# A field-interaction network (DLRM tower) on one core: where the gathers of a round stand among GpSimd's subtractions

## The chip, the cores and the metric

The kernel runs on 1 core of one Trainium2 chip. The metric is the device time of one execution in microseconds; the time shown is the median of several runs.

## The reference

For 512 samples, 32 embedding tables give one row of 16 numbers each. These go through three layers of feature crossing (a product of every field with every field of the layer before, then a 128-row linear map and a relu), are summed over the 16 numbers, joined with 16 dense features and passed through a small dense network.

```python
e = jnp.stack([tbl_0[ids[:, 0]], ..., tbl_31[ids[:, 31]]], axis=1)      # (512, 32, 16)
for i in range(n_layers):                                               # 3 layers, x0 = h = e at first
    z = (x0[:, :, None, :] * h[:, None, :, :]).reshape(B, F * G, E)
    y = jax.nn.relu(jnp.einsum('oc,bce->boe', Ws[i], z) + bs[i][None, :, None])
    if i != n_layers - 1:
        half = y.shape[1] // 2
        x_keep, h = (y[:, :half, :], y[:, half:, :])
    else:
        x_keep, h = (y, y)
    xs.append(x_keep)
z = jnp.sum(jnp.concatenate(xs, axis=1), axis=2)                        # (512, 256)
h = jnp.concatenate([z, dense_ctx], axis=1)
h = jnp.maximum(h @ W_top1 + b_top1, 0.0)
h = jnp.maximum(h @ W_top2 + b_top2, 0.0)
y = h @ W_top3
```

## The kernel before

The 512 samples are cut into 16 tiles of 32 samples; with the 16 numbers of an embedding a tile has 512 columns. A program of its own for each engine walks through the same list PLACES: rounds r = -1 to 18, each with 18 places. PATTERN says which layer has an item (a group of the crossing product, two chunks of 128 rows) at a place: layer 0 for tile r + 1, layer 1 for tile r, layer 2 for tile r - 1. In a full round places 0 and 1 belong to layer 0, places 2, 3, 4, 6, 8, 10, 12 and 14 to layer 1 (groups 0 to 7), and places 5, 7, 9, 11, 13, 15, 16 and 17 to layer 2 (groups 0 to 7). Round 0 has a shorter pattern.

An item goes through the engines like this:

- VectorE makes the product z (L496). For layer 0 its inputs are xs and xy, both in SBUF; for layers 1 and 2 they are xb in SBUF and h in PSUM. The product of layer 0's remaining rows is xy<-xy (L501), its later subtraction zrest (L506).
- Groups 1, 4 and 7 of layers 1 and 2, and all of layer 0, are multiplied whole by TensorE (L593). The other groups are split: ScalarE rounds z to zh (L410), TensorE multiplies zh by two parts of the weights (L586, L587), and the difference zl = z - zh is multiplied too (L605), two items later or at the last group of the tile.
- The difference is made by VectorE for groups 0, 3 and 6 of layer 2 (L511), and by GpSimd for the rest (L387). GpSimd's subtractions thus stand at places 2, 4, 6, 9, 10, 12 and 15, in order for groups (1,0), (1,2), (1,3), (2,2), (1,5), (1,6), (2,5), where (layer, group).
- ScalarE also applies the relus: of layer 0 at place 15, of layer 1 at place 0 of the next round (h by L433, keep by L437), of layer 2 at place 3 two rounds on (L426). VectorE sums what is kept (L519, L527).
- The dense network's products (L619, L622, L638, L644, L657) come once for four tiles, the first time in round 4.

GpSimd also issues the gathers (L380): eight indirect DMAs for a tile, each reading one column of idx, into one of four slots of xg. The gathers of tiles 0 to 2 stand ahead of the rounds; the eight of tile r + 3 are placed in rounds 0 to 12 at the places of GATHER_AT. The first of a tile waits until the tile four before it has been stored from its slot. At a place with a gather and a subtraction, the gather comes first. SyncE's queue waits for the eight gathers of a tile, stores it in DRAM (L293 to L298), and reads it back in three arrangements: xy (L303), xs (L308) and xb (L334).

Each engine's instructions run in the order written, and wait for one another on semaphores.

Of the kernel before, what the change touches and what calls it, by code (L numbers as in the profile page):

```python
# [51 lines left out]
LAST_DENSE_FIRST_AT = (1, 11)  # L52
MLP_AT = ((2, 12), (2, 16), (3, 3))
MLP_RELU_AT = ((2, 16), (3, 2), (3, 8))
GATHER_AT = (2, 4, 6, 8, 10, 12, 14, 16)


def is_split(layer, g):
# [12 lines left out]
def item_at(r, place):  # L71

    pattern = pattern_of(r)
    if place >= len(pattern):
        return None
    layer = pattern[place]
    t = r + (1, 0, -1)[layer]
    return (layer, t, order_of(layer, t)[pattern[:place].count(layer)]) if 0 <= t < TILES else None
# [94 lines left out]
def cin_tower(nc, t_, out):  # L173
    with ExitStack() as ctx:
# [201 lines left out]
        def _(pool):  # L376
            def gather(t, i):
                if i == 0 and t >= X_SLOTS:
                    pool.wait_ge(s_xx, 64 * (t - X_SLOTS + 1))
                pool.indirect_dma_start(  # L380
                    xg[:, t % X_SLOTS, i * E:(i + 1) * E], None, t_["table"],
                    bass.IndirectOffsetOnAxis(ap=idx[:, t * GATHERS + i:t * GATHERS + i + 1].bitcast(U32), axis=0)
                ).then_inc(s_xg[t % X_SLOTS], 16)
# [12 lines left out]
            for r, place in PLACES:  # L396
                if place in GATHER_AT and 0 <= r < TILES - 3:
                    gather(r + 3, GATHER_AT.index(place))
                item = item_at(r, place)
# [354 lines left out]
```

## Time and profile before

| | us |
|---|---|
| median of 3 runs | 516.28 |
| these runs | 513.92, 516.28, 517.63 |
| the profiled execution's own time | 518.59 |
| its span, first to last instruction | 516.80 |
| TensorE busy | 481.0 (93%) |
| VectorE busy | 438.8 (85%) |
| GpSimd busy | 404.6 (78%) |
| ScalarE busy | 260.1 (50%) |

The mean granted TensorE clock is 0.993 of full speed. The durations in the rows come from the profiled execution. PE is TensorE, DVE VectorE, ACT ScalarE, POOL GpSimd, SP SyncE; L with a number is a line of the kernel. An engine's busy time counts its instructions' durations; matmuls overlap one another, so that a row's duration is longer than its share of the sequence, and the difference of two starts tells more. What stands in brackets behind a row is the idle time ahead of it and what ended it.

### The profile page before, as it was taken

How to read it: one execution, taken by the hardware profiler on the slowest of the kernel's cores; microseconds unless marked ns; L12 is line 12 of the kernel's file. 1: busy time of each engine (PE TensorE's matmuls, PEld its weight loads, DVE VectorE, ACT ScalarE, POOL GpSimd, SP SyncE). 2: the span in 40 equal slices, each digit the busy share in tenths (PEclk: the TensorE clock that was granted, in tenths of full speed). 3: DMA queues.
4: the chain of work that ended last, by engine and by line, in shares of the span. 5: the costliest groups of instructions: out<-in, count | busy, mean ns of one | idle time of the engine just before them, and what ended most of it. 6: DMA issues, size and time to landing. Idle time of an engine off the chain costs nothing.

```text
span 516.8 us, 5149 instructions
## 1 busy us (share of the span) xinstructions
PE 481.0 (93%) x1678; PEld 304.0 (59%) x1678; DVE 438.8 (85%) x412; ACT 260.1 (50%) x316; POOL 404.6 (78%) x241
## 2 busy tenths in 40 slices
PE   0488899999999999999999999999999999999996
PEld 0144365655665666566666666566666667566664
DVE  0378798989899898989898998989899997987981
ACT  1142546455645637555556636555555636555441
POOL 5878498998989898988989898888989673746650
PEclk9998999999999999999999999999999999999998
DMA  7678967756656575747656565746656464350000
GB/s 277 196 288 258 397 216 278 240 224 216 224 162 239 181 249 191 266 186 233 245 153 225 173 241 192 264 187 230 221 160 252 177 228 163 126 200 0 1 1 0
DMA packets 35757, 102.86 MB, mean 199 GB/s; under 512 B 6001, under 2 KB 18545, under 8 KB 27410
## 3 DMA queue, kind: packets, MB, share of 16 engines
q1 hardware_dynamic: 31138, 100.78, 54.0%
q0 software_dynamic: 4096, 1.06, 2.6%
q10 hardware_dynamic: 496, 0.69, 0.4%
q8 instruction: 13, 0.21, 0.2%
q14 instruction: 14, 0.11, 0.1%
HBM read 97.26 MB, written 5.24 MB: 198 GB/s over the span
## 4 chain that ended last, share of the span: by engine, by line
PE 67%; POOL 3%; DVE 1%; ACT 1%; issue 1%; DVEq 0%; ACTq 0%
PE y L593 31%; PE y L605 11%; PE y L586 11%; PE y L587 10%; POOL zl L387 2%; DVE z L496 1%; PE top L644 1%; PE top L622 1%; POOL xg L380 1%; PE top L638 1%; PE top L619 1%; PE y L611 0%; ACT zh L410 0%; PE y L650 0%; PE h L650 0%
## 5 line engine op out<-in xcount | busy, mean ns | idle before, releaser
L387 POOL TENSOR_TENSOR zl<-z,zh 128x1024 fp32r<-128x1024 f32 x108 | 258.4, 2397 | 69.3 <-ACT zh L410 68.1
L496 DVE TENSOR_TENSOR z<-xb,h 128x1024 f32<-128x1024 f32 x209 | 247.1, 1215 | 5.9 <-ACT h L433 3.4
L593 PE MATMUL y<-z,w_whole 128*128 128x512 f32 x512 | 239.5, 595 | 4.6 <-DVE z L496 3.8
L410 ACT ACTIVATE zh<-z 128x1024 fp32r<-128x1024 f32 x113 | 119.6, 1058 | 141.0 <-DVE z L496 135.2
L380 POOL DMA_INDIRECT xg<-in_table,idx x128 | 145.5, 1137 | 26.6 <-issue 24.7
L593 PEld LDWEIGHTS y<-z,w_whole 128*128 128x128 f32 x512 | 96.3, 190 | 84.8 <-issue 70.8
L586 PE MATMUL y<-zh,w_hi 128*128 128x512 f32 x320 | 133.0, 416 | 4.3 <-ACT zh L410 4.3
L605 PE MATMUL y<-zl,w_hi 128*128 128x512 f32 x320 | 130.0, 496 | 3.2 <-POOL zl L387 3.2
L587 PE MATMUL y<-zh,w_lo 128*128 128x512 f32 x320 | 125.4, 392 | 0.0
L605 PEld LDWEIGHTS y<-zl,w_hi 128*128 128x128 f32 x320 | 60.4, 190 | 49.6 <-issue 37.9
L511 DVE TENSOR_TENSOR zl<-z_psum,zh 128x1024 fp32r<-128x1024 f32 x47 | 57.5, 1224 | 31.2 <-ACT zh L410 31.0
L586 PEld LDWEIGHTS y<-zh,w_hi 128*128 128x128 f32 x320 | 60.1, 188 | 26.7 <-issue 10.0
L587 PEld LDWEIGHTS y<-zh,w_lo 128*128 128x128 f32 x320 | 60.1, 188 | 16.2 <-issue 3.8
L496 DVE TENSOR_TENSOR z_psum<-xb,h 128x1024 f32<-128x1024 f32 x47 | 57.5, 1224 | 0.3 <-ACT h L433 0.3
L433 ACT ACTIVATE h<-y,bias 64x512 f32<-64x512 f32 x64 | 41.7, 651 | 28.9 <-PE y L605 24.8
L410 ACT ACTIVATE zh<-z_psum 128x1024 fp32r<-128x1024 f32 x47 | 47.9, 1019 | 4.7 <-PE y L605 2.1
L496 DVE TENSOR_TENSOR z<-xs,xy 128x1024 f32<-128x1024 f32 x32 | 41.9, 1340 | 9.8 <-DMA xs<-xx 9.7
L416 ACT ACTIVATE zrest<-xy 128x512 fp32r<-128x512 f32 x16 | 10.1, 630 | 33.7 <-DVE xy L501 33.6
L664 PE MATMUL top<-w_whole 128*128 128x512 f32 x14 | 8.1, 725 | 19.4 <-DMA xx<-xg 19.4
L437 ACT ACTIVATE keep<-y,bias 64x512 f32<-64x512 f32 x32 | 21.9, 683 | 0.8
L426 ACT ACTIVATE keep<-y,bias 128x512 f32<-128x512 f32 x16 | 11.0, 688 | 19.2 <-PE y L605 19.0
L664 PEld LDWEIGHTS top<-w_whole 128*128 128x128 f32 x14 | 3.2, 239 | 22.9 <-DVE w_rest L551 19.4
(48 smaller groups left out, 133.7 us busy)
## 6 DMA issues: line engine op xcount, KB each, us to landing
xb<-xx SPq DMA_DIRECT2D x64, 1024.0 KB, 5.2
xs<-xx SPq DMA_DIRECT2D x31, 512.0 KB, 5.4
xy<-xx SPq DMA_DIRECT2D x32, 256.0 KB, 4.5
xx<-xg SPq DMA_DIRECT2D x31, 128.0 KB
xg<-in_table,idx POOLq DMA_INDIRECT x128, 4.0
z<-in_w_split SPq DMA_DIRECT2D x1, 1280.0 KB, 6.7
wt<-in_wt SPq DMA_DIRECT2D x2, 512.0 KB
xx<-xg SPq DMA_DIRECT2D x31, 32.0 KB
```

The lines of the kernel that those rows point to most:

```text
L380: pool.indirect_dma_start(xg[:, t % X_SLOTS, i * E:(i + 1) * E], None, t_["table"], bass.IndirectOffsetOnAxis(ap=idx[:, t * GATHERS + i:t ...
L387: pool.tensor_tensor(zl_of(layer, t, g), z_of(layer, t, g), zh_of(layer, t, g).bitcast(F32), ALU.subtract).then_inc(s_zl_pool, 1)
L410: act.activation(zh_of(layer, t, g), z_of(layer, t, g), ACT.Copy).then_inc(s_zh, 1)
L433: act.activation(h[layer + 1][half, :], y[layer][passed, :], ACT.Relu, bias=bias[passed, layer:layer + 1]).then_inc(s_h[layer + 1], 1)
L437: act.activation(keep01[kept, t % KEEP01_SLOTS, :], y[layer][kept, :], ACT.Relu, bias=bias[kept, layer:layer + 1]).then_inc(s_keep[layer], 1)
L496: dve.tensor_tensor(z_of(layer, t, g), many, one.unsqueeze(1).broadcast_to([P, GC, N]), ALU.mult).then_inc(s_z, 1)
L511: dve.tensor_tensor(zl_of(layer, t, g), z_of(layer, t, g), zh_of(layer, t, g).bitcast(F32), ALU.subtract).then_inc(s_zl_dve, 1)
L586: pe.matmul(acc, w_hi[:, n, j, :], zs[:, j, :], start=opens and j == 0, stop=False)
L587: pe.matmul(acc, w_lo[:, n, j, :], zs[:, j, :], start=False, stop=False)
L593: step = pe.matmul(acc, w_whole[:, n, j, :], zs[:, j, :], start=opens and j == 0, stop=ends and j == GC - 1)
L605: step = pe.matmul(y[layer][:, :], w_hi[:, n, j, :], zs[:, j, :], start=False, stop=ends and j == GC - 1)
L664: pe.matmul(top[:, :], w_whole[:, 0, 0, :], w_whole[:, 0:2, :, :].rearrange("p g c n -> p (g c n)"), start=True, stop=True)
```

## The change

One number of the list of places changes. Index i of the list is the place of gather i of the tile.

```diff
-GATHER_AT = (2, 4, 6, 8, 10, 12, 14, 16)
+GATHER_AT = (0, 2, 4, 6, 8, 12, 14, 16)
```

GpSimd's order within a round, G for a gather and S with the place for a subtraction:

```
before      G S2 G S4 G S6 G S9 G S10 G S12 G S15 G
after     G G S2 G S4 G S6 G S9   S10 G S12 G S15 G
```

With the last gather of the round before, two gathers stand ahead of S2 before the change and three after it.

## Rows read from the trace of the kernel before

**Rows 1.** Busy time in stretches of 30 us, by engine, with TensorE's clock

```profile
130.00:160.00 30.00, 29.26 (x100) 18.45 (x99) 28.11 (x28) 16.82 (x20) 27.02 (x16) 1.00 0.61 207
...
190.00:220.00 30.00, 30.00 (x119) 19.69 (x118) 28.11 (x27) 17.79 (x26) 26.98 (x17) 1.00 0.65 225
```

**Rows 2.** Waits of TensorE from 60 us on: us in total, times, longest

```profile
PE y L605 <- POOL zl L387: 3.2, 4, 1.1
```

**Rows 3.** Timeline of TensorE, rounds 3 and 4: start, duration, instruction

```profile
135.19 0.73 PE L605 MATMUL y<-zl,w_hi 128*128 128x512 f32 x2 [0.74 <-POOL zl L387]
...
141.04 0.40 PE L586 MATMUL y<-zh,w_hi 128*128 128x512 f32 x1
...
147.65 0.79 PE L586 MATMUL y<-zh,w_hi 128*128 128x512 f32 x1
...
163.94 0.73 PE L605 MATMUL y<-zl,w_hi 128*128 128x512 f32 x2 [0.72 <-POOL zl L387]
```

**Rows 4.** The chain that ended last, in order of time: start, duration, what

```profile
169.97 0.89 PE top L619 x8
170.86 1.08 PE top L622 x8
...
253.56 1.72 PE y L593 x4
...
281.32 1.72 PE y L593 x4
```

**Rows 5.** Timeline of GpSimd in rounds 1, 3 and 4

```profile
82.30 2.42 POOL L387 TENSOR_TENSOR zl<-z,zh 128x1024 fp32r<-128x1024 f32 x1
...
129.17 2.42 POOL L387 TENSOR_TENSOR zl<-z,zh 128x1024 fp32r<-128x1024 f32 x1
...
132.72 2.42 POOL L387 TENSOR_TENSOR zl<-z,zh 128x1024 fp32r<-128x1024 f32 x1
...
139.81 2.41 POOL L387 TENSOR_TENSOR zl<-z,zh 128x1024 fp32r<-128x1024 f32 x1
142.38 1.76 POOL L380 DMA_INDIRECT xg<-in_table,idx  x1 [0.16 <-issue]
144.45 1.42 POOL L380 DMA_INDIRECT xg<-in_table,idx  x1 [0.30 <-issue]
147.35 2.39 POOL L387 TENSOR_TENSOR zl<-z,zh 128x1024 fp32r<-128x1024 f32 x1 [1.49 <-ACT zh L410]
```

**Rows 6.** Timeline of VectorE, at the heads of four rounds

```profile
83.69 3.25 DVE L496 TENSOR_TENSOR z<-xs,xy 128x1024 f32<-128x1024 f32 x2
...
112.96 2.71 DVE L496 TENSOR_TENSOR z<-xs,xy 128x1024 f32<-128x1024 f32 x2
...
140.56 1.22 DVE L511 TENSOR_TENSOR zl<-z_psum,zh 128x1024 fp32r<-128x1024 f32 x1 [1.83 <-ACT zh L410]
141.70 2.75 DVE L496 TENSOR_TENSOR z<-xs,xy 128x1024 f32<-128x1024 f32 x2
...
344.51 2.35 DVE L496 TENSOR_TENSOR z<-xs,xy 128x1024 f32<-128x1024 f32 x2
```

**Rows 7.** Timeline of ScalarE, end of round 3 and head of round 4

```profile
139.52 1.00 ACT L410 ACTIVATE zh<-z_psum 128x1024 fp32r<-128x1024 f32 x1
...
146.22 1.06 ACT L410 ACTIVATE zh<-z 128x1024 fp32r<-128x1024 f32 x1 [0.50 <-DVE z L496]
```

**Rows 8.** All gathers: duration in ns, least, median and most

```profile
L380 POOL DMA_INDIRECT xg<-in_table,idx x128: 940/958/2943, 4.0 to 403.0; - x128
```

**Rows 9.** Timeline of all engines, 28 to 30 us

```profile
28.61 0.94 POOL L380 DMA_INDIRECT xg<-in_table,idx  x1 [0.31 <-issue]
28.78 0.69 DVE L506 TENSOR_TENSOR zrest<-xy,zrest 64x512 fp32r<-64x512 f32 x1 [0.70 <-ACT zrest L416]
```

**Rows 10.** Timeline of all engines, at the start of round 1

```profile
59.96 1.06 ACT L410 ACTIVATE zh<-z 128x1024 fp32r<-128x1024 f32 x1 [2.26 <-DVE z L496]
...
61.16 0.47 PE L586 MATMUL y<-zh,w_hi 128*128 128x512 f32 x1 [2.52 <-ACT zh L410]
```

## The prediction, made before the changed kernel was run

> **What bounds the kernel now.** I read the busy time by stretch first. From 130 to 160 us TensorE is busy for 29.26 of 30 us, from 190 to 220 us for 30.00 of 30 [rows 1], and so in the stretches behind until the last tile. So there are two regimes, and the change can only shorten the first one, or break the second one. Next came the waits of TensorE: of all that it waits for from 60 us on, the largest part is GpSimd's subtraction, four times, 3.2 us [rows 2]. The timeline of TensorE puts these four at one place, once in each of rounds 1 to 4: it is place 12, the lower product (L605) of group 5 of layer 1. Two of them stand in the rows, at 135.19 and 163.94 us, 28.75 us apart [rows 3]. In a later round without dense products, TensorE comes by the same place every 27.76 us (253.56 to 281.32) [rows 4]. So each early round costs TensorE 28.75 - 27.76 = 0.99 us of lost time, and the last loss is in round 4; behind it stands nothing but TensorE's own work up to the last tile.
>
> I call GpSimd's seven subtractions of a round by their places: S2, S4, S6, S9, S10, S12, S15. S10 runs from 132.72 to 135.14 us, and TensorE starts 0.05 us later [rows 3, 5]: that wait is a true release. S10 had its rounded input long before; it stood behind S9 and a gather.
>
> Why are the early rounds 28.75 us apart and not less? VectorE has only one pause in a round, 1.83 us ahead of its subtraction at 140.56, for ScalarE's rounding of group (2,6), which ends at 139.52 + 1.00 = 140.52 [rows 6, 7]. ScalarE gets to that rounding after the relu of layer 0. This ring of VectorE and ScalarE has neither TensorE nor GpSimd in it, with one exception, and the change touches it. At the head of the round VectorE makes two products z<-xs,xy, the only z whose two inputs both lie in SBUF (for the others h is in PSUM). Undisturbed the pair takes 2.35 us (344.51). It took 3.25 us at 83.69, 2.71 at 112.96, 2.75 at 141.70 [rows 6]. What differs is S15 of the round before: at 82.30 + 2.42 = 84.72 and at 139.81 + 2.41 = 142.22 us it still ran for 1.03 and 0.52 us after VectorE's pair had started [rows 5]. The stretch of the pair is 0.90 and 0.40 us, each time the overlap less 0.12. I read it as VectorE held by GpSimd until its subtraction is over.
>
> The Trainium skill has the same mechanism, in SBUF — State Buffer, "Who interferes with whom": a VectorE instruction with two SBUF inputs and a GpSimd instruction that reads SBUF share a port, and the one that starts first keeps the other out. The trace agrees by these 0.90 and 0.40 us.
>
> **The change part by part.** Eight gathers a round before and after, the same indices in the same order; only their places in GpSimd's queue differ.
>
> *Removed, between S9 and S10.* S9 ends at 129.17 + 2.42 = 131.59, S10 begins at 132.72 [rows 5]. The gather with its issue is worth 1.13 us. S10, S12 and S15 all move up by it; their inputs are rounded early enough. This holds in rounds 1 to 12.
>
> *Added, at the round's head.* Two gathers stand there now (142.38 for 1.76 us, 144.45 for 1.42 us, 0.30 us apart), then 1.48 us of idle time until S2 at 147.35, which waits for ScalarE's rounding that ends at 146.22 + 1.06 = 147.28 [rows 5, 7]. Their normal duration is 0.96 us [rows 8]; I take the excess for the wait behind VectorE's products of two SBUF inputs. After the change S15 ends at 141.09, 0.61 us before VectorE's pair begins. The first gather runs from 141.25 for some 0.95 us; the second begins at 142.5 inside VectorE's first product (141.70 to about 142.83) and ends about 0.95 us behind that, 143.8; the third, from 144.1, is like the second of today, 1.42 us, and ends at 145.5. S2 would then be free about as long before its input as today, for the whole run has moved up by 1.13 us and its first gather lost its stretch. Bounds for the third gather: 0.94 us, and 2.94 us, the longest of all 128 [rows 8]; even that ends at 147.0. So S2 stays where its input puts it, and I book the addition at nothing. Its cover is ScalarE's rounding of the first product of layer 1; without it S2, S4, S6 and S9, queued behind, would each be late by the excess.
>
> *What VectorE gets back.* S15 no longer overlaps the pair: 0.90 us at 83.69, 2.71 - 2.35 = 0.36 at 112.96, 0.40 at 141.70 [rows 6]. That makes 1.26 us up to the end of round 3 and 1.66 us in round 4. One question is open: the first gather now starts before VectorE's pair and runs into it. The nearest row says that this costs nothing: at 28.78 VectorE's two-input zrest took 0.69 us, its usual time, while a gather that began at 28.61 was running [rows 9].
>
> *SyncE's queue and the DMAs.* The store of a tile waits for its eighth gather, which now starts 1.13 us earlier; so stores and the loads behind them come no later, and the tile is used two rounds on. The first gather of a tile carries a wait, for the stores of four tiles before; those were issued rounds ago. If it did hold, two gathers and all subtractions would stand behind it.
>
> **The sum.** With S10 1.13 us earlier, what is late next for TensorE? Place 16, the rounded product of group (2,6): ScalarE ends it at 140.52 and TensorE starts on it at 141.04 [rows 3, 7], a slack of 0.52, less some 0.14 us from a rounding's end to TensorE's start (59.96 + 1.06 = 61.02, then 61.16) [rows 10], so 0.38. At that place TensorE can be earlier than today by 0.38 plus what VectorE has gained, 1.26: 1.64 us. In round 4 the rounded product of (1,0) is ready 0.37 us ahead of TensorE's 147.65 [rows 3, 7], which allows 0.23 + 1.66 = 1.89, no tighter. Then TensorE no longer waits at S10 of round 4: another 0.99 us, if S10 allows 1.13 + 1.66 = 2.79 against the 1.64 + 0.99 = 2.63 wanted; it does. At place 16 of round 4 the first dense products stand ahead (0.89 + 1.08 us) [rows 4], so nothing binds there, and from here TensorE's own work sets the end. The gain is 2.6 us. The profiled execution took 518.59 us, its span 516.80; it would become 516.0. The runs shown have the median 516.28, 2.3 us below the profiled one, so I forecast 516.28 - 2.6 = 513.7 us, 0.5% less.
>
> Bounds: if VectorE gains nothing, TensorE is capped by S10's own 1.13 us (the (1,0) rounding would allow 0.23 + 0.99 = 1.22): 1.1 us. If all of TensorE's early idle time went, it would be 3.2 us plus about 0.25 for each of four restarts (0.99 lost where the profile counts some 0.74), 4.2 us. So 512.1 to 515.2.
>
> **Rivals.**
> 1. *The gathers hold VectorE in S15's place.* The first gather starts 0.45 us before VectorE's pair and lasts 0.95; were VectorE to wait for its end, 0.50 - 0.12 = 0.38 us would come back, as much as the 0.36 and 0.40 won. Only the 0.90 at 83.69 would be kept: there S15 would end at 83.59 and the gather begin at 83.75, behind VectorE's start. Caps: round 4's (1,0) 0.23 + 0.90 = 1.13, plus 0.99, 2.1 us: 514.2 us. For it: GpSimd's subtraction does hold VectorE. Against it: the 0.69 us at 28.78. The skill's rule in the section named above, that the first to start keeps the port for its whole instruction, would give this result.
> 2. *A gain without VectorE, or none.* TensorE's wait is only handed on, to S12 or to a rounding; 0 to 1.1 us, 515.2 to 516.3 us. For it: the slacks around are small, 0.37 and 0.52 us. Against it: the stretch of the pair follows S15 in each row.
> 3. *Slower: the run of three gathers makes GpSimd the bound.* GpSimd's own round is 28.75 less 1.48 idle, 27.27 us. Take off the moved gather, 1.13, and the stretch of the first, 1.76 - 0.95 = 0.81; if the second and the third took the longest duration, 2.94 us, add 2.94 - 1.42 = 1.52 and 0.30 + 2.94 = 3.24: 30.1 us, 1.3 us over the 28.75 of now, in 11 rounds: up to 14 us, 530 us. It decides from where the run at the head is longer than about 5.9 us, 1.48 more than the 4.4 (141.1 to 145.5) that I work out. For it: gathers do stretch beside VectorE. Against it: VectorE has only three such instructions in a row here, the pair of 2.35 us and the small product xy behind it (L501), too little to hold two gathers for 2 us each.
> 4. *The change does not do what it says:* the wait of the tile's first gather holds the round's head. It would cost what the stores lag; among the waits of the trace no gather waits for a store.
>
> **How the numbers follow.** Forecast 0.58, rival 1 0.13, rival 2 0.20, rival 3 with rival 4 0.05, and 0.04 for a gain that I don't see. A change of under 1% (5.2 us) can't be told from none in this kernel, whose runs lie 3.7 us apart unchanged. The bounds give 512.1 to 516.3; the spread of the runs shown (2.4 below, 1.4 above the median) widens this by about 1.3 on either side, to 510.8 to 517.4. Faster by over 1% would need more than all of TensorE's idle time before round 5: 0.04. Slower by over 1%: rivals 3 and 4, 0.05. The rest, 0.91, is within 1%.
>
> **What would show it.** S9 to S10 2.4 us apart; three gathers in a row at the head and still over 1 us of idle time before S2; the pair of z<-xs,xy at the head back at 2.35 us in every round; early rounds 28.35 us apart in place of 28.75; TensorE's waits for the subtraction nearly gone, with short ones for the rounding of (2,6) in their place; TensorE's idle time 2.6 us less. The prediction is wrong if S2's idle time is gone, if that pair is still 2.7 us long (rival 1), or if TensorE idles anywhere after 165 us.

## The result

The changed kernel takes 514.85 us (median of 22 runs, 512.58 to 516.15), the kernel before beside it 517.5 us (22 runs, 513.92 to 519.98). The ratio is 0.9952, 95% interval 0.9939 to 0.9965: 0.48% faster, 2.5 us, where 2.6 us were forecast. It is clear of noise and yet within 1%. The three runs that were known ahead lay a little low: the median of before is 517.5 us with more of them, so the time itself came out at 514.85 us in place of 513.7.

The span of the profiled execution fell by more, from 516.80 to 513.0 us. That number has to be taken apart before it is used. I cut both executions at three points: the start of S2 in round 1, the first dense product (L619, round 4), and the last tile's first L638. The marks of the kernel before:

```profile
61.10 2.39 POOL L387 TENSOR_TENSOR zl<-z,zh 128x1024 fp32r<-128x1024 f32 x1 [7.58 <-ACT zh L410]
...
169.80 1.05 PE L619 MATMUL top<-sum,wt 128*128 128x128 f32 x8
...
508.79 0.49 PE L638 MATMUL top<-sum,wt 128*128 128x128 f32 x2 [1.50 <-DVE sum L527]
```

and of the changed kernel, whose first L619 stands further down:

```profile
59.77 2.38 POOL L387 TENSOR_TENSOR zl<-z,zh 128x1024 fp32r<-128x1024 f32 x1 [6.55 <-ACT zh L410]
...
504.89 0.49 PE L638 MATMUL top<-sum,wt 128*128 128x128 f32 x2 [1.50 <-DVE sum L527]
```

| us | before | after | difference |
|---|---|---|---|
| start to S2 of round 1 | 61.10 | 59.77 | -1.33 |
| S2 of round 1 to first L619 | 108.70 | 106.14 | -2.56 |
| first L619 to L638 of the last tile | 338.99 | 338.98 | 0.0 |
| L638 to the last L657 | 5.51 | 5.63 | +0.1 |

The first row can't be read as the change: only one more gather is issued before S2 of round 1, and experiments 1 to 4 scatter here from 59.82 to 63.29 us. The second row is the change. The third is the same to a hundredth of a microsecond: from round 4 on TensorE's own work sets the time, with two waits at the last tile, 0.78 us for a relu and the 1.50 us above, that both kernels have.

Busy time after, in the stretches of [rows 1]; the last line of [rows 1] has its counterpart in the same 30.00 of 30 us:

```profile
130.00:160.00 30.00, 29.65 (x102) 18.78 (x101) 28.11 (x28) 16.15 (x19) 26.71 (x17) 1.00 0.67 228
...
190.00:220.00 30.00, 30.00 (x118) 19.40 (x117) 28.11 (x27) 18.52 (x26) 26.86 (x16) 1.00 0.59 207
```

The waits of TensorE after, from 60 us on. The line of [rows 2], the subtraction, is gone altogether; the rounding stands first. 1.8 us of it is the start of round 1, as before (there 2.5):

```profile
PE y L586 <- ACT zh L410: 2.6, 3, 1.8
```

TensorE's timeline after, against [rows 3]: the two new waits, both at place 16, the rounded product of (2,6), in rounds 2 and 3, and the first dense product, the mark used above:

```profile
109.66 0.50 PE L586 MATMUL y<-zh,w_hi 128*128 128x512 f32 x1 [0.40 <-ACT zh L410]
...
138.03 0.50 PE L586 MATMUL y<-zh,w_hi 128*128 128x512 f32 x1 [0.35 <-ACT zh L410]
...
165.91 1.05 PE L619 MATMUL top<-sum,wt 128*128 128x128 f32 x8
```

GpSimd's timeline after, against [rows 5]. S9 and S10 are now one line ("x2", 4.78 us for two); at the head stand three gathers, and S2 has the same idle time before it as it had with two (1.48 us here, 1.49 in [rows 5]):

```profile
107.66 2.41 POOL L387 TENSOR_TENSOR zl<-z,zh 128x1024 fp32r<-128x1024 f32 x1
110.23 0.96 POOL L380 DMA_INDIRECT xg<-in_table,idx  x1 [0.16 <-issue]
111.50 1.31 POOL L380 DMA_INDIRECT xg<-in_table,idx  x1 [0.30 <-issue]
113.11 1.43 POOL L380 DMA_INDIRECT xg<-in_table,idx  x1 [0.30 <-issue]
116.03 2.38 POOL L387 TENSOR_TENSOR zl<-z,zh 128x1024 fp32r<-128x1024 f32 x1 [1.48 <-ACT zh L410]
...
126.63 4.78 POOL L387 TENSOR_TENSOR zl<-z,zh 128x1024 fp32r<-128x1024 f32 x2
...
144.40 2.38 POOL L387 TENSOR_TENSOR zl<-z,zh 128x1024 fp32r<-128x1024 f32 x1 [1.48 <-ACT zh L410]
```

S2 to S2 is 28.37 us (116.03 to 144.40), where it was 28.7 to 28.8. In what follows, the head of a round is the part of it around S2, where the gathers stand in a row, the pair is VectorE's two products z<-xs,xy there, and its stretch is what it takes over 2.35 us. VectorE's timeline after, against [rows 6]: S15 ends at 110.07, before the pair begins, and the pair takes 2.35 us, although a gather is running from 110.23 to 111.19. Only at the head of round 2 is a small stretch left, 2.40 us; there a gather started 0.01 us after the pair:

```profile
82.35 2.40 DVE L496 TENSOR_TENSOR z<-xs,xy 128x1024 f32<-128x1024 f32 x2
...
110.78 2.35 DVE L496 TENSOR_TENSOR z<-xs,xy 128x1024 f32<-128x1024 f32 x2
...
139.15 2.35 DVE L496 TENSOR_TENSOR z<-xs,xy 128x1024 f32<-128x1024 f32 x2
```

### The profile page after: what moved, and what is told of

Its sections match the earlier page's. It is cut to its first block, busy times and chain, and to the rows that moved or that the text cites. A ratio compares the mean times of both kernels' runs of the same rounds, so it can differ in the third digit from the quotient of the medians.

```text
span 513.0 us, 5149 instructions
## 1 busy us (share of the span) xinstructions
PE 481.8 (94%) x1678; PEld 304.6 (59%) x1678; DVE 434.8 (85%) x412; ACT 259.6 (51%) x316; POOL 397.6 (77%) x241
## 3 DMA queue, kind: packets, MB, share of 16 engines
q0 software_dynamic: 4096, 1.06, 2.4%
## 4 chain that ended last, share of the span: by engine, by line
PE 86%; POOL 5%; DMA 4%; issue 2%; ACT 2%; SPq 1%; DVE 0%; DVEq 0%; ACTq 0%
PE y L593 39%; PE y L586 14%; PE y L587 14%; PE y L605 14%; POOL xg L380 5%; DMA xb<-xx 2%; DMA xg<-in_table,idx 1%; PE top L644 1%; PE top L622 1%; PE top L638 1%; DMA xx<-xg 1%; PE y L611 1%; PE top L619 1%; ACT zh L410 1%; ACT h L433 0%
## 5 line engine op out<-in xcount | busy, mean ns | idle before, releaser
L380 POOL DMA_INDIRECT xg<-in_table,idx x128 | 139.3, 1088 | 28.3 <-issue 26.4
L496 DVE TENSOR_TENSOR z<-xs,xy 128x1024 f32<-128x1024 f32 x32 | 37.9, 1219 | 8.0 <-DMA xs<-xx 8.0
L664 PE MATMUL top<-w_whole 128*128 128x512 f32 x14 | 9.4, 826 | 19.5 <-DMA xx<-xg 19.5
L416 ACT ACTIVATE zrest<-xy 128x512 fp32r<-128x512 f32 x16 | 10.1, 630 | 30.9 <-DVE xy L501 30.7
```

The costliest lines, as they stand in the source:

```text
L380: pool.indirect_dma_start(xg[:, t % X_SLOTS, i * E:(i + 1) * E], None, t_["table"], bass.IndirectOffsetOnAxis(ap=idx[:, t * GATHERS + i:t ...
L496: dve.tensor_tensor(z_of(layer, t, g), many, one.unsqueeze(1).broadcast_to([P, GC, N]), ALU.mult).then_inc(s_z, 1)
L664: pe.matmul(top[:, :], w_whole[:, 0, 0, :], w_whole[:, 0:2, :, :].rearrange("p g c n -> p (g c n)"), start=True, stop=True)
```

## The experiments

All are the kernel before or the changed one with a line or two altered; the cuts show the lines that differ. Each was timed in five rounds against the kernel before on the same chip. "Segment" is the second row of the table above, S2 of round 1 to the first L619; in the kernel before it is 108.70 us. It leaves out the scatter at both ends of the program. One disturbance falls into it: in runs 3, 4, 5 and 7 TensorE's clock was at the lower of its two levels for some 3 us just behind S2 of round 1. From 60 to 64 us the granted clock was 0.57 to 0.66 of full speed there, and 1.00 in the other six profiled executions. Run 3, the clock third from the end:

```profile
60.00:64.00 4.00, 3.66 (x7) 2.04 (x8) 4.00 (x4) 1.87 (x3) 3.55 (x3) 0.62 1.01 410
```

TensorE falls behind by 1.0 to 1.3 us: from S2 to the whole product of (1,7) in round 1 it takes 19.44 us in run 3, 18.17 in the changed kernel. In runs 3, 4 and 5 it waits for another engine again later (at 161.52, 166.57 and 139.19 us), so the lag was made up, and their segments can be used. In run 7 it is not; see there.

**1. The same stream, one gather on.** The change does two things: in GpSimd's stream one gather moves, and within a tile the gathers 0 to 4 are issued one step earlier, since index i of the list is gather i. This run issues all eight gathers of a tile one step earlier and leaves the stream as it was.

```diff
-GATHER_AT = (2, 4, 6, 8, 10, 12, 14, 16)
+GATHER_AT = (0, 2, 4, 6, 8, 10, 12, 14)
```

> All gathers one place forward, the last one of a tile moves from place 16 to the front of the round: GpSimd's order of gathers and subtractions is the same as before the change (two gathers at the head, one between S9 and S10), only each gather belongs one step earlier to its tile, so that a tile is stored some us sooner. Theory (the gain comes from when S10 and S15 run): no change, within 0.1%. Rival (the gain of the change comes from the tile's earlier store and loads): 0.5% faster, as the change was.

Measured: ratio 0.9993, interval 0.9973 to 1.0013. Segment 108.77 us. TensorE waits for the subtraction four times as before (3.3 us). So the earlier store of the tile is worth nothing that can be measured.

**2. S10 alone.**

```diff
-GATHER_AT = (2, 4, 6, 8, 10, 12, 14, 16)
+GATHER_AT = (2, 4, 6, 8, 11, 12, 14, 16)
```

> The gather between S9 and S10 stands behind S10 in place of the head of the round; S10 comes 1.13 us earlier, S12 and S15 not at all. Theory: VectorE's pair z<-xs,xy keeps its stretch (2.7 us), VectorE gains nothing, TensorE gains S10's 1.13 us and no more: 1.1 us, 0.2% faster; early rounds stay 28.75 us apart. Rival 1 (the whole gain is TensorE's wait for S10): 2.5 us, 0.5% faster. Rival 2 (the whole gain is VectorE's): no change.

Measured: ratio 0.9979, interval 0.9960 to 0.9997, 1.1 us; the segment, 108.11 us, is only 0.59 us shorter. VectorE's pair kept its stretch (2.77 and 2.80 us in rounds 3 and 4) and S2 to S2 stayed at 28.8 us. The direction and the order of size are the theory's, but the trace shows a limit that was not in the expectation. GpSimd and then TensorE in round 4 of this kernel:

```profile
156.81 4.79 POOL L387 TENSOR_TENSOR zl<-z,zh 128x1024 fp32r<-128x1024 f32 x2
161.76 0.95 POOL L380 DMA_INDIRECT xg<-in_table,idx  x1 [0.16 <-issue]
163.02 0.94 POOL L380 DMA_INDIRECT xg<-in_table,idx  x1 [0.30 <-issue]
163.97 2.38 POOL L387 TENSOR_TENSOR zl<-z,zh 128x1024 fp32r<-128x1024 f32 x1
```

```profile
164.45 1.88 PE L593 MATMUL y<-z,w_whole 128*128 128x512 f32 x4
166.41 0.74 PE L605 MATMUL y<-zl,w_hi 128*128 128x512 f32 x2
```

S12, which this kernel does not move, ends at 166.35, and TensorE's lower product of (1,6) starts at 166.41, 1.96 us after the item ahead of it, where without a wait it is 1.31 (before: 166.70 to 168.01). In the kernel before S12 ended at 165.03 + 2.38 = 167.41, 0.60 us ahead of TensorE's 168.01: that slack is the whole gain. The wait was handed on to the next subtraction. The change moves S12 along with S10 and so escapes it.

**3. S15 alone.**

```diff
-GATHER_AT = (2, 4, 6, 8, 10, 12, 14, 16)
+GATHER_AT = (0, 2, 4, 6, 8, 10, 12, 16)
```

> The gather between S12 and S15 moves to the head of the round, where three then stand; S15 comes 1.13 us earlier, the gather between S9 and S10 stays. Theory: the pair z<-xs,xy takes 2.35 us at every head, early rounds are 28.35 us apart, TensorE still waits for S10 in each, and gains what VectorE has gained by round 4: 1.7 us, 0.3% faster. Rival 1 (all from S10): no change. Rival 2 (all VectorE's): 2.5 us, 0.5% faster.

Measured: ratio 0.9973, interval 0.9951 to 0.9995, 1.4 us; segment 107.09 us, 1.61 us shorter (1.66 expected). The pair takes 2.35 us (2.38 at the head of round 2), and TensorE still meets S10, in rounds 3 and 4, for a smaller wait; VectorE, then TensorE:

```profile
139.63 2.35 DVE L496 TENSOR_TENSOR z<-xs,xy 128x1024 f32<-128x1024 f32 x2
```

```profile
133.13 0.73 PE L605 MATMUL y<-zl,w_hi 128*128 128x512 f32 x2 [0.35 <-POOL zl L387]
...
161.52 0.73 PE L605 MATMUL y<-zl,w_hi 128*128 128x512 f32 x2 [0.36 <-POOL zl L387]
```

This is the larger half of the change, and it comes from a step that never waits for anything in the list of waits: VectorE's instruction is only longer. By their times alone runs 2 and 3 can't be told apart, as the intervals overlap; the segments and the rows tell them apart. Run alone the two parts give 0.59 and 1.61 us, together 2.56. The remaining 0.36 us needs both; that it is S12's earlier end fits run 2, but was not run by itself.

**4. S15 later: the suspected cost doubled and more.**

```diff
-GATHER_AT = (2, 4, 6, 8, 10, 12, 14, 16)
+GATHER_AT = (2, 4, 6, 8, 10, 12, 13, 14)
```

> Double the suspected cost: one gather moves from the head of the round to between S12 and S15, so that S15 ends 1.13 us later; S10 is where it was, GpSimd's work is the same. Theory: VectorE's pair is held for 0.40 + 1.13 us, the pair takes about 3.9 us, the ring of VectorE, ScalarE and now GpSimd takes 28.75 + 1.15 = 29.9 us a round, more than TensorE's mean of 29.2 over four rounds, so that all rounds with gathers are bound by it: about 4 us in rounds 1 to 4 and 0.7 us in each of 8 more, 9 to 10 us, 1.8% slower. Rival (the stretch of the pair costs nothing, VectorE has slack): no change.

Measured: ratio 1.0167, interval 1.0138 to 1.0195, 8.6 us slower. The same instructions on every engine, S10 in the same place behind S2, and the time is 1.7% longer. GpSimd's S15 of round 3, the gather behind it and the next S2, then VectorE's pair:

```profile
142.46 2.37 POOL L387 TENSOR_TENSOR zl<-z,zh 128x1024 fp32r<-128x1024 f32 x1
144.99 1.77 POOL L380 DMA_INDIRECT xg<-in_table,idx  x1 [0.16 <-issue]
149.96 2.39 POOL L387 TENSOR_TENSOR zl<-z,zh 128x1024 fp32r<-128x1024 f32 x1 [3.20 <-ACT zh L410]
```

```profile
143.11 3.95 DVE L496 TENSOR_TENSOR z<-xs,xy 128x1024 f32<-128x1024 f32 x2
```

S15 ends at 144.83, 1.72 us after the pair began; the pair is 1.60 us longer than 2.35. That is again the overlap less 0.12, now at four times the size. S2 to S2 is 29.98 us (119.98 to 149.96), and GpSimd idles for 3.20 us of each round: it is not short of time, its last subtraction only lies in VectorE's way. The segment is 3.7 us longer, and the stretch behind it, which is 338.98 or 338.99 us in the other profiled executions of this study, is 345.44: now TensorE idles in later rounds too (29.02 of 30 us busy from 250 to 280 us). The two make 10.1 us, where 9 to 10 were expected; the times show less, in the profiled execution because its ends came out shorter (60.05 us up to S2 of round 1 and 4.12 us behind L638, against 61.10 and 5.51).

**5. Five gathers in a row.**

```diff
-GATHER_AT = (2, 4, 6, 8, 10, 12, 14, 16)
+GATHER_AT = (0, 1, 2, 8, 12, 14, 16, 17)
```

> Five gathers in a row at the head of the round, none behind S2, S4 and S9 (only S6, S10 and S12 have one behind them). Theory: the head's gap grows by 1.13 us with each gather taken out from between subtractions, and an added gather costs 1.24 to 1.43 us of it, so that S2 still has 0.8 us or more of idle time before its input and GpSimd ends no round later: as fast as the changed kernel, 0.5% under the kernel before. Rival (the run of gathers becomes the bound): S2's idle time gone, slower than the changed kernel by 1% or more.

Measured: ratio 0.9940, interval 0.9920 to 0.9960, the same as the changed kernel beside it (0.9939, run 8); segment 106.07 us. The time came out as expected, a step under it didn't. GpSimd at the head of round 4:

```profile
139.09 0.96 POOL L380 DMA_INDIRECT xg<-in_table,idx  x1 [0.16 <-issue]
140.36 1.98 POOL L380 DMA_INDIRECT xg<-in_table,idx  x1 [0.30 <-issue]
142.65 1.43 POOL L380 DMA_INDIRECT xg<-in_table,idx  x1 [0.30 <-issue]
144.38 0.94 POOL L380 DMA_INDIRECT xg<-in_table,idx  x1 [0.30 <-issue]
145.63 0.94 POOL L380 DMA_INDIRECT xg<-in_table,idx  x1 [0.30 <-issue]
146.59 7.10 POOL L387 TENSOR_TENSOR zl<-z,zh 128x1024 fp32r<-128x1024 f32 x3
```

S2's idle time is gone: its input was rounded at 144.43 + 1.06 = 145.49, and it starts at 146.59, 1.1 us late. I had let the head's gap grow with each gather taken out; but with none behind S2 and S4 the subtractions soon run into their own roundings (GpSimd idles 0.7 us ahead of S9 in each round), so that, counted from S2 of round 1, S15 of round 3 comes only 0.74 us sooner than in the changed kernel (136.54 - 60.99 = 75.55 against 136.06 - 59.77 = 76.29), where I had counted on 2.26. S2 ends at about 148.9 all the same, and TensorE asks for its result only at 150.10; S4 follows without a gather between. A run of gathers at the head that is 1.1 us too long still costs nothing here.

**6. The rounding of (2,6) ahead of the relu**, on the changed kernel.

```diff
 def relu0_due(r, place):
     t = r + 1
-    return t if 0 <= t < TILES and place == place_of_last(1, r) + 1 else None
+    return t if 0 <= t < TILES and place == place_of_last(1, r) + 2 else None
```

> The changed kernel, with ScalarE's relu of layer 0 one place later, so that the rounding of (2,6) stands ahead of it. Theory (after the change the ring of VectorE and ScalarE with its pause of 1.83 us is what is left in the early rounds): VectorE's pause goes, its pair then meets S15 again, and the ring goes over GpSimd at about 22.5 + 5.1 = 27.6 us a round, under TensorE's 27.76; TensorE's waits of 0.40 and 0.35 us for the rounding go: 0.7 to 0.9 us under the changed kernel, 0.65% under the kernel before. Rival (ring not in VectorE and ScalarE): as the changed kernel.

Measured: ratio 0.9928, interval 0.9904 to 0.9952, against 0.9939 of the changed kernel in the same runs; the medians are 514.26 and 515.04 us. The difference, 0.8 us, is as expected, but the intervals overlap. In the profile it is clearer: segment 104.54 us, 1.60 less than the changed kernel. VectorE and GpSimd of this kernel, end of round 3 and head of round 4:

```profile
136.11 1.23 DVE L511 TENSOR_TENSOR zl<-z_psum,zh 128x1024 fp32r<-128x1024 f32 x1
137.25 3.41 DVE L496 TENSOR_TENSOR z<-xs,xy 128x1024 f32<-128x1024 f32 x2
```

```profile
136.02 2.42 POOL L387 TENSOR_TENSOR zl<-z,zh 128x1024 fp32r<-128x1024 f32 x1
...
143.57 2.39 POOL L387 TENSOR_TENSOR zl<-z,zh 128x1024 fp32r<-128x1024 f32 x1 [0.24 <-ACT zh L410]
```

VectorE's pause of 1.83 us is gone, and its pair, now earlier, meets S15 again (1.19 us of overlap, 3.41 - 2.35 = 1.06 us of stretch). S2 to S2 is 27.57 us in rounds 3 to 4 (116.00 to 143.57), the 27.6 expected, and TensorE is busy for 30.00 of 30 us from 100 to 130 and from 130 to 160 us: it has become the bound of the early rounds too. The 1.60 us are more than the 0.75 us that the list of waits names for the changed kernel. From the whole product of (1,7) to that of (2,7) TensorE took 4.32, 4.70 and 4.65 us in rounds 1 to 3 of the changed kernel, here 4.02 or 4.03: 1.6 us in all. A wait that is listed with 0.40 us costs TensorE 0.67.

**7. The same with four gathers ahead.**

```diff
-GATHER_AT = (0, 2, 4, 6, 8, 12, 14, 16)
+GATHER_AT = (0, 1, 2, 4, 6, 12, 14, 16)
```

> As the run before it, with the gather between S6 and S9 at the head too: four gathers there, S15 another 1.13 us earlier. Theory: VectorE's pair is held less, but TensorE is the bound already: no further gain, 0.65% under the kernel before. Rival (GpSimd still in the ring's way): a further 0.1 to 0.2%.

Measured: ratio 0.9921, interval 0.9893 to 0.9949, not to be told from run 6. The segment, 105.84 us, holds the low clock described above. Behind it the two kernels are alike: from the whole product of (1,7) in round 1 to the first L619 they take 86.39 us (79.31 to 165.70) and in run 6 86.37 (79.02 to 165.39), with no wait of TensorE between. The fourth gather at the head brings nothing more, as expected: the pair is stretched less (3.23 us in place of 3.41 in round 4), but TensorE's own work is the bound.

**8. The changed kernel again.**

> The changed kernel once more, beside the three others on the same chip: 0.5% under the kernel before.

Measured: ratio 0.9939, interval 0.9917 to 0.9961; segment 106.14 us, the same as in the first profile of it to a hundredth.

## Why the prediction was right or wrong, by its steps

- *Two regimes, and a gain only in rounds 1 to 4.* Right. From the first dense product on, nine of the ten profiled executions take 338.98 or 338.99 us; only run 4 differs.
- *The gather between S9 and S10 is worth 1.13 us.* Right: S9 and S10 take 4.78 us in one piece. That S10 alone would give 1.1 us (the lower bound of the sum, and rival 2) was too much by the profile, 0.59 us; there the next limit is S12's slack of 0.60 us, a step that the lower bound left out; the change moves S12 as well.
- *VectorE held by S15, 0.90, 0.36 and 0.40 us.* Right, with 0.85 in place of 0.90 got back, and shown in both directions: the stretch is the overlap less 0.12 or 0.13 us with 0.5 and 1.0 us of overlap [rows 5, 6], 1.19 (run 6) and 1.72 (run 4), and without overlap it is gone (run 3). The products that take h from PSUM don't stretch beside a subtraction: three in a row take 3.46 to 3.48 us in all ten profiled executions. Here VectorE and GpSimd before:

```profile
95.15 3.47 DVE L496 TENSOR_TENSOR z<-xb,h 128x1024 f32<-128x1024 f32 x3
...
96.91 2.38 POOL L387 TENSOR_TENSOR zl<-z,zh 128x1024 fp32r<-128x1024 f32 x1
```

- *The third gather costs nothing, S2 stays on its input.* Right from round 3 on: 1.48 or 1.49 us of idle time before and after, as worked out; the durations 0.96, 1.31, 1.43 us against 0.95, about 1.3, and 1.42. In round 2 the idle time was 0.83 us, not the "over 1 us" named as a sign, since the second gather of that head took 1.95 us beside the pair; it was still enough, so that neither rival 3 nor rival 4 came about.
- *Rival 1, the gather holds VectorE.* Refuted by the changed kernel's own rows: a gather that starts 0.55 us before the pair and runs 0.41 us into it leaves it at 2.35 us. The most that a gather cost the pair was 0.03 to 0.07 us, where both started within 0.03 us of each other (2.40 us at 82.35; 2.38 in run 3, 2.41 and 2.42 in run 5, 2.42 in run 8). In the other direction the gather is held by VectorE: 1.31 us for one that starts 0.72 us into the pair, 1.98 (run 5) for one that starts 0.05 us into it, against 0.96. What the Trainium skill states of a GpSimd instruction that reads SBUF (SBUF — State Buffer, "Who interferes with whom"), that the one that starts first keeps the other out, is so here for a subtraction that runs when the pair starts, and not for a gather that does.
- *Next limit: the rounding of (2,6) in round 3.* Right: both new waits are there. Counted from S2 of round 1, that product came at 141.04 - 61.10 = 79.94 us before, and at 138.03 - 59.77 = 78.26 after: 1.68 us earlier, where 1.64 was worked out. Two sizes in it were off and nearly cancel: the product starts 0.06 us behind the end of its rounding (136.97 + 1.00 = 137.97, then 138.03), not 0.14, and 0.05 us of stretch stayed at 82.35. The second term, 0.99 us for S10's wait of round 4, brings 1.68 to 2.67, and the segment shows 2.56. The difference is a small cost that the sum left out: behind a wait TensorE's next product starts only 0.34 us later (138.03, 138.37), without one 0.24 us (141.04, 141.28). The first line is the changed kernel's, the second that of the kernel before:

```profile
138.37 0.40 PE L587 MATMUL y<-zh,w_lo 128*128 128x512 f32 x1
...
141.28 0.39 PE L587 MATMUL y<-zh,w_lo 128*128 128x512 f32 x1
```

- *Where the base stood.* I subtracted from a median of three runs, which was 1.2 us under that of 22; the forecast time was low by that, the forecast difference wasn't.

## What to carry to other kernels

An instruction of VectorE with two inputs in SBUF gets longer, without any wait in the list, by about the time that a subtraction of GpSimd still runs beside it; when such instructions differ in length from round to round, look at what GpSimd does at that moment, and move its reading of SBUF off them. When an item is moved, list the slack of every later item of the same queue, moved or not, for the gain ends at the smallest. And before spans of a few tenths of a per cent are compared, cut them at marks that the change can't touch, and see that the granted clock between the marks is the same in both.

## What the runs showed of the hardware that was not expected

The scatter of unchanged code is larger than the effect, and it lies in the two ends. Up to S2 of round 1 the ten profiled executions take 59.77 to 63.29 us. At the other end the last dense products, from L638 to L657, take 5.51 to 5.75 us in six executions and 4.12 or 4.13 in four, 1.5 us apart, and this goes with TensorE's granted clock. The changed kernel and run 6, their last 9 us:

```profile
504.00:513.00 9.00, 5.31 (x28) 4.48 (x28) 1.64 (x4) 1.38 (x5) 0.00 (x0) 0.81 0.00 0
```

```profile
502.00:511.00 9.00, 4.69 (x32) 3.46 (x30) 1.65 (x4) 1.95 (x5) 0.00 (x0) 1.00 0.00 0
```

The third column from the end is the clock, 0.81 and 1.00 of full speed: in the first the clock was at the lower of its two levels from 507 to 510 us (granted 0.50). Ahead of these last 9 us lay hundreds of microseconds of full load in both, and the waits ahead of the dense products were the same, 1.50 and 0.46 us. The falls at 61 to 64 us in runs 3, 4, 5 and 7 came behind a wait of TensorE of 2.3 to 2.7 us; in the kernel before it had waited 2.52 us at that place, and the clock stayed at 1.00. Why the clock falls in one execution and not in another stays open. In between, TensorE at the full clock repeats itself to 0.01 us in 339.
